# Local attention on one Trainium2 core: projections and window tiles in two stages, or in one unrolled stage

## What was changed

The two stages become one, fully unrolled: at step i every engine does its part of unit i, i-1, i-2 and so on, in a fixed order. The projections are written into the A banks, between the uses of the same banks for the transposed queries and keys and for the output. The copy of the values moves from VectorE to ScalarE. The inverse norm is made per unit by GpSimd, as max and power -0.5, instead of one square root on ScalarE and one reciprocal on VectorE for all. The values of the current window are read from a ring of three in place, without the copy by DMA; keys have two buffers. The weights of attention are loaded one stage earlier (in `local_start`, and in the MLP of the layer before), and all engines that use them wait for all 11 loads.

```diff
@@ engine streams of the old stages
-                with pool.Fori(0, SEQ_TILES) as c:
-                    for b in range(BATCH):
-                        pool.wait_ge(qkv_ready[b], c)
-                        pool.tensor_copy(hs[b][:], sh.hT[:, b, bass.ds(c * P, P)]).then_inc(staged[b], 1)
...
-                act.activation(norm[:], norm[:], ACT.Sqrt).then_inc(root, 1)
...
-                step(dve.tensor_scalar(norm[:], norm[:], D_NORM_MIN, None, ALU.max))
-                step(dve.reciprocal(t.rnorm[:], norm[:]))
@@ weights
-                sp.wait_ge(wo_loaded, 16)
-                m.sync_load(sp, d, layer)
+                w.sync_load(sp, d, 0)            # local_start
...
+                if out is None:                  # local_mlp
+                    w.sync_load(sp, d, layer + 1)
@@ sync: values
+                for u in range(D_UNITS):
+                    b, c = u % BATCH, u // BATCH
+                    sp.wait_ge(pv_done[b], c)
+                    sp.wait_ge(v_copied[b], c + 1)
+                    if c:
+                        sp.dma_start(v_before[b][0:D_WINDOW], v_tile(b, c - 1)[D_WINDOW:]).then_inc(v_moved[b], 16)
+                    sp.dma_start(v_before[b][D_WINDOW:], v_tile(b, c)[0:D_WINDOW]).then_inc(v_moved[b], 16)
+                    if u == 6:
+                        m.sync_load(sp, d, layer)
@@ gpsimd
+                def sines(b, c):
+                    pool.wait_ge(qk_copied[b], c + 1)
+                    pool.wait_ge(qkT_ready[b], c)
...
+                def powers(b, c):
+                    total = norm[:, BATCH * c + b, :]
+                    pool.wait_ge(summed[b], c + 1)
+                    pool.tensor_scalar(total, total, D_NORM_MIN * D_NORM_MIN, None, ALU.max).then_inc(norm_ready[b], 1)
+                    pool.wait_ge(norm_ready[b], 2 * c + 1)
+                    pool.tensor_tensor(total, total, power[:], ALU.pow).then_inc(norm_ready[b], 1)
...
+                for i in STEPS_TO_END:
+                    at(move_keys, i - 3)
+                    at(norms, i - 2)
+                    at(powers, i - 1)
+                    at(sines, i)
@@ tensor
+                def project_qk(b, c):
...
+                    if c >= 2:
+                        pe.wait_ge(q_copied[b], c - 1)
+                        pe.wait_ge(k_copied[b], c - 1)
+                    for k in range(2):
+                        mm = pe.matmul(A[b][:, k, :], hT[:, b, c * P:(c + 1) * P], w.wqkv[:, k * D_INNER:(k + 1) * D_INNER],
+                                       start=True, stop=True)
+                    mm.then_inc(qk_ready[b], 1)
+
+                def project_v(b, c):
+                    pe.wait_ge(squared[b], c + 1)
+                    pe.wait_ge(qk_copied[b], c + 1)
+                    pe.matmul(A[b][:, 1, :], hT[:, b, c * P:(c + 1) * P], w.wqkv[:, 2 * D_INNER:],
+                              start=True, stop=True).then_inc(v_ready[b], 1)
...
+                for i in STEPS_TO_END:
+                    at(project_qk, i)
+                    at(project_v, i - 1)
+                    at(turn_out, i - 6)
+                    at(turn_probs, i - 5)
+                    at(scores, i - 4)
+                    at(turn_qk, i - 3)
+                    at(weigh, i - 5)
+                    at(project, i - 6)
@@ scalar
+                for i in STEPS_TO_END:
+                    at(copy_qk, i)
+                    at(copy_probs, i - 5)
+                    at(square, i)
+                    at(copy_keys, i - 3)
+                    at(copy_queries, i - 3)
+                    at(exponents, i - 4)
+                    at(copy_v, i)
+                    at(copy_out, i - 5)
@@ vector
+                for i in STEPS_TO_END:
+                    at(maxima, i - 4)
+                    at(less_maxima, i - 4)
+                    at(outputs, i - 5)
+                    at(sum_squares, i)
+                    at(cosines, i - 1)
+                    at(add_output, i - 6)
+                    at(rotate, i - 1)
```

More of the change, by code:

```diff
@@ L1479, in stage_local, with local_start @@
         g.first = s.sb("first", [P, P])
-        local_start(nc, g, d, r, mask)
+        w = AttentionWeights(s)
+        local_start(nc, g, d, r, mask, w)
         for layer in range(D_DEPTH):
[L1482 to L1488, removed]
+            with Scope(nc, f"mw{layer}") as t:
+                m = MlpWeights(t)
+                local_attention(nc, g, d, r, mask, w, m, layer)
+                local_mlp(nc, g, d, r, w, m, layer, out if layer == D_DEPTH - 1 else None)
+def local_start(nc, g, d, r, mask, w):
     with Scope(nc, "ls") as s:
@@ L1509, in _ @@
                 ln.vector_apply(dve, g.x, r)
[L1512 to L1556, removed]
 class MlpWeights:
@@ L1594, in sync_load @@
         sp.dma_start(self.b2[:], d["L1_ffn_b2"][layer].partition_broadcast(P)).then_inc(self.loaded, 16)
-def local_attention(nc, g, d, r, mask, m, layer):
-    with Scope(nc, f"la{layer}") as s:
[L1599 to L1609, removed]
@@ L1724, in local_windows, with __init__, sync_load, wait @@
-def local_windows(nc, g, r, mask, t, m, layer):
-    with Scope(nc, f"lw{layer}") as s:
+class AttentionWeights:
+    LOADS = 11
+    def __init__(self, s):
+        self.wqkv = s.sb("wqkv", [DIM, 3 * D_INNER])
+        self.wo = s.sb("wo", [P, D_PAIRS, DIM])
+        self.turn = s.sb("turn", [P, SEQ_TILES, 2, 2, D_HEAD])
+        self.params = s.sb("params", [P, 2, 2, D_HEAD])
+        self.loaded = s.sem("att_loaded")
+    def sync_load(self, sp, d, layer):
+        for k in range(3):
+            cols = slice(k * D_INNER, (k + 1) * D_INNER)
+            sp.dma_start(self.wqkv[:, cols], d["L1_ffn_wqkv"][layer][:, cols]).then_inc(self.loaded, 16)
+        sp.dma_start(self.turn[:], d["c_local_turn"]).then_inc(self.loaded, 16)
+        for n, name in enumerate(("q", "k")):
+            row = d[f"L1_ffn_{name}_scale"][layer]
+            sp.dma_start(self.params[:, 0, n, :], row.partition_broadcast(P)).then_inc(self.loaded, 16)
+            sp.dma_start(self.params[:, 1, n, 0:D_HALF], row[D_HALF:].partition_broadcast(P)).then_inc(self.loaded, 16)
+            sp.dma_start(self.params[:, 1, n, D_HALF:], row[0:D_HALF].partition_broadcast(P)).then_inc(self.loaded, 16)
+        sp.dma_start(self.wo[:], d["L1_ffn_wo"][layer].rearrange("(k p) c -> p k c", p=P)).then_inc(self.loaded, 16)
+    def wait(self, eng, layer):
+        eng.wait_ge(self.loaded, 16 * self.LOADS * (layer + 1))
@@ L1728, in per_sequence, with local_attention @@
+D_UNITS = BATCH * SEQ_TILES
+D_QK_RING, D_V_RING = 2, 3
+def local_attention(nc, g, d, r, mask, w, m, layer):
+    with Scope(nc, f"la{layer}") as s:
         def per_sequence(name, shape):
             return [s.sb(f"{name}{b}", shape) for b in range(BATCH)]
+        hT = s.sb("hT", [DIM, BATCH, SEQ + 1])
+        qk = s.sb("qk", [P, BATCH, D_QK_RING, 2, D_HEADS, D_HEAD])
+        v = s.sb("v", [P, BATCH, D_V_RING, D_HEADS, D_HEAD + 1])
+        squares = per_sequence("squares", [P, 2 * D_HEADS, D_HEAD])
+        norm = s.sb("norm", [P, D_UNITS, 2 * D_HEADS])
+        power = s.sb("power", [P, 2 * D_HEADS])
@@ L1745, in each @@
             return s.sems(name, BATCH)
+        zeroed = s.sem("zeroed")
+        turned_h = s.sem("turned_h")
+        low = s.sem("low")
+        high = s.sem("high")
+        table_done = s.sem("table_done")
+        qk_ready = each("qk_ready")
+        squared = each("squared")
+        qk_copied = each("qk_copied")
+        v_ready = each("v_ready")
+        v_copied = each("v_copied")
+        v_moved = each("v_moved")
+        summed = each("summed")
+        norm_ready = each("norm_ready")
         sin_done = each("sin_done")
@@ L1750, in local_windows @@
         qkT_ready = each("qkT_ready")
+        q_copied = each("q_copied")
+        k_copied = each("k_copied")
         keys_moved = each("keys_moved")
-        qkT_copied = each("qkT_copied")
         s_ready = each("s_ready")
@@ L1757, in local_windows @@
         pT_copied = each("pT_copied")
-        v_moved = each("v_moved")
         pv_done = each("pv_done")
@@ L1765, in local_windows, with at, v_tile, qk_tile @@
         vstep = s.sem("vstep")
-        VSTEPS = 3 * BATCH
+        GROUPS = TILES // 4
+        ORDER = (0, 2, 1, 3)
+        ZEROED = 5
+        STEPS_TO_END = range(D_UNITS + 9)
+        def at(work, u):
+            if 0 <= u < D_UNITS:
+                work(u % BATCH, u // BATCH)
+        def v_tile(b, c):
+            return v[:, b, c % D_V_RING, :, :]
+        def qk_tile(b, c):
+            return qk[:, b, c % D_QK_RING, :, :, :]
         with s.block() as block:
@@ L1770, in _ @@
             def _(sp):
-                with sp.Fori(0, SEQ_TILES) as c:
-                    for b in range(BATCH):
-                        parts = ((v_before[b][0:D_WINDOW], t.v[D_WINDOW:, b, bass.ds(c, 1), :, :]),
-                                 (v_before[b][D_WINDOW:], t.v[0:D_WINDOW, b, bass.ds(c + 1, 1), :, :]),
```

(202 more changed lines are left out.)

191 lines of the change are left out of this document (40 added, 151 removed).

## What the kernel has to compute

```python
def _layer(x, wqkv, qs, ksc, wo, lg, lb, w1, b1, w2, b2):
    h = shift_token(x)
    q, k, v = jnp.split(h @ wqkv, 3, axis=-1)
    q, k, v = (to_heads(q), to_heads(k), to_heads(v))
    q = l2norm(q) * qs                  # t / clip(norm(t), 1e-12)
    k = l2norm(k) * ksc
    q, k = rotary_xpos(q, k)            # q * cos * scale + rotate_half(q) * sin * scale, ...
    o = local_attention(q, k, v)        # each window of 64 attends to itself and the one before
    x = x + o.transpose(0, 2, 1, 3).reshape(b, n, INNER) @ wo
    h = layernorm(shift_token(x)) * lg + lb
    a, g = jnp.split(h @ w1 + b1, 2, axis=-1)
    return x + (a * gelu(g)) @ w2 + b2
```

## Where the time went without the edit

| quantity | value |
|---|---|
| time, median of 3 runs | 1228.61 us (1227.81 to 1230.62) |
| profiled execution: own time, span in the trace | 1235.97 us, 1234.2 us |
| busy over the span: TensorE, VectorE, ScalarE, GpSimd | 80%, 58%, 48%, 25% |
| mean granted TensorE clock | 0.897 of full speed |
| local start, first layer (start of its first and of the next stage's first instruction) | 737.7 to 747.8 us |
| first layer: projections | 747.8 to about 801 us |
| first layer: windows | 802 to about 941 us |
| first layer: MLP | 942 to 988 us |
| sum of squares on VectorE (line 1711), one | 1220 ns |
| copy of the values on VectorE (line 1708), one | 692 ns |
| square, and copy of queries and keys, on ScalarE (lines 1695, 1696), one | 1023, 1019 ns |

### One profiled run, no edit

The page is one execution under the profiler, slowest core; times in us unless marked ns, Lnnn a source line. Parts: engine busy times, 40 slices in busy tenths (PEclk is TensorE's granted clock), DMA queues, the critical chain, the costliest instruction groups (busy, mean ns, idle before and its releaser), DMA issues. The chain is left out here.

```text
span 1234.2 us, 21872 instructions
## 1 busy us (share of the span) xinstructions
PE 985.8 (80%) x7914; PEld 642.9 (52%) x7914; DVE 719.1 (58%) x1254; ACT 596.0 (48%) x857; POOL 309.2 (25%) x435
## 2 busy tenths in 40 slices
PE   5458888888699999997838747748887995688878
PEld 4222333322567777775538743337775642467755
DVE  3778888870321111114658846768884557788744
ACT  2305677678244443433767434625553255354532
POOL 0002222224000000000007911176640112666302
PEclk8858999999699999997869978969997988799979
DMA  4421110004000000000000002012220022022201
GB/s 137 127 78 47 35 28 2 2 2 138 2 1 1 0 0 0 0 0 18 1 0 0 1 21 73 19 43 79 69 75 14 1 72 54 25 81 69 70 1 35
DMA packets 33904, 43.82 MB, mean 36 GB/s; under 512 B 10414, under 2 KB 19758, under 8 KB 33582
## 3 DMA queue, kind: packets, MB, share of 16 engines
q1 hardware_dynamic: 31764, 38.83, 11.0%
q10 hardware_dynamic: 2080, 4.19, 1.1%
HBM read 21.58 MB, written 4.19 MB: 21 GB/s over the span
## 5 line engine op out<-in xcount | busy, mean ns | idle before, releaser
L639 ACT ACTIVATE hd_probs<-hd_ring 128x1024 f32<-128x1024 f32 (+1 forms) x192 | 147.8, 816 | 85.4 <-PE hd_ring L572 83.2
L837 PEld LDWEIGHTS moe_ps<-early_moe_w,moe_hidden 128*128 128x128 f32 x1024 | 133.2, 192 | 57.5 <-issue 57.1
L881 ACT ACTIVATE moe_hidden<-moe_ps,moe_b 128x512 f32<-128x512 f32 x128 | 87.9, 687 | 129.6 <-PE moe_ps L826 129.6
L925 DVE SCALAR_TENSOR_TENSOR all_x<-moe_ps,moe_weight,all_x 128x128 f32 x128 | 36.0, 344 | 186.4 <-PE moe_ps L837 186.4
L837 PE MATMUL moe_ps<-early_moe_w,moe_hidden 128*128 128x128 f32 x1024 | 133.6, 275 | 0.0
L826 PE MATMUL moe_ps<-moe_xT,early_moe_w 128*128 x256 | 131.8, 602 | 0.0
L657 DVE TENSOR_REDUCE hd_block_max<-hd_ring 128x2 f32<-128x1024 f32 x96 | 115.8, 1219 | 14.9 <-PE hd_ring L551 8.0
L551 PE MATMUL hd_ring<-att_ka,att_qa 48*128 48x512 bf16 (+3 forms) x384 | 66.4, 360 | 35.6 <-PEq L57 19.5
L589 PE MATMUL hd_ot<-hd_probs,hd_v_pad 128*32 128x512 f32 (+3 forms) x768 | 84.2, 515 | 3.9 <-POOL hd_probs L522 3.0
L1789 POOL TENSOR_TENSOR lw_turned<-la_qk,la_turn 128x512 f32 (+1 forms) x64 | 82.1, 1306 | 20.8 <-POOLq L57 20.0
L1683 PE MATMUL lq_ps<-lq_wqkv,lq_hs 128*128 128x512 f32 x192 | 84.6, 603 | 3.1 <-POOL lq_hs L1661 3.1
(11 more groups left out here) (329 smaller groups left out, 2069.4 us busy)
## 6 DMA issues: line engine op xcount, KB each, us to landing
lw_v_before<-la_v SPq DMA_DIRECT2D x64, 130.0 KB, 2.3
lw_v_now<-la_v SPq DMA_DIRECT2D x32, 260.0 KB, 2.4
att_parts<-prj_parts SPq DMA_DIRECT2D x24, 128.0 KB, 2.4
att_qa<-att_parts SPq DMA_DIRECT2D x96, 32.0 KB
early_moe_w<-L_ffn_W ACTq DMA_DIRECT2D x1, 2048.0 KB
la_turn<-c_local_turn SPq DMA_DIRECT2D x2, 1024.0 KB, 6.4
att_ka<-att_parts SPq DMA_DIRECT2D x16, 96.0 KB
lq_wqkv<-L_ffn_wqkv SPq DMA_DIRECT2D x6, 256.0 KB
```

Source lines behind the costliest of these rows:

```text
L639: act.activation(probs[:, n // 2 % A_PROBS, :, p, 0:w], ring[:, buf, :, 0:w], ACT.Exp).then_inc(free[buf], 1)
L837: mm = pe.matmul(ps[:, EO + e % 2, tl * P:(tl + 1) * P], hidden[:, k % 4, tl * P:(tl + 1) * P], g.moe_w2[:, e, c, :], start=(c == 0 and tl ...
L881: act.activation(hidden[:, k % 4, :], ps[:, k % 4, :], ACT.Gelu_apprx_tanh, bias=b1[:, e, c:c + 1]).then_inc(gelu_done[k % 4], 1)
```

## Timing with the edit

Change in run time: -1.5%.

The kernel after the change took 1212.03 us (median of 4 runs, 1209.19 to 1218.08), beside 1229.61 us (median of 4) of the kernel before: ratio 0.9854, 95% interval 0.9811 to 0.9897. It is faster by 17.6 us; forecast were 60.

The account below looks back on a forecast made before the run. TensorE was to bound the merged loop at 8.95 us a tile, taken as 9.2 a step; 165 us a layer instead of 193.5, with some 3 us from earlier weights, made 1228.6 - 60 = 1169 us, range 1152 to 1193.

Parts of the forecast that it names:

- 4.7 and a small power: GpSimd's work per tile in the merged loop: 4.7 us plus a power given no duration.
- a reserve: VectorE in the merged loop: 7.4 us of work a tile, leaving 1.5 us spare under TensorE's 8.95.
- 21 until the first scores: Start of a layer's attention: 5 us of transposes, then about 16 until the first scores.
- 12 of 9.2 us and three short ones: Steps after the first scores: 12 full at 9.2 us, three without projections at 7, 131 us together.
- 13 for the tail: End of a layer's attention: the 13 us tail of the kernel before, taken as unchanged.
- The 16 us of that run-in: Start of a layer's attention, after 5 us of transposes: about 16 us until the first scores.
- TensorE's term: Merged tile loop: TensorE as the new limit, 6.35 + 2.6 = 8.95 us a tile.
- The earlier weights: Second layer, where the first tiles wait: loading attention weights earlier gives some 3 us.
- The strongest way to the other side: Merged loop: in-order queues of four engines form a ring, steps 12 us, kernel about 1241 us; slower given 0.03.
- The milder form: Merged loop: VectorE and GpSimd slow each other, steps 10 us, kernel 1187 us; called likelier, no number given.

Follow-up runs that it names:

- the four runs of that kernel: The kernel after the change with the three loads of the stage ahead issued before the 11 weight loads: median of four 1207.35 us (1198.88 to 1215.04), ratio 0.9807.

## Looking back

### Why the prediction was wrong

The prediction said faster, and that held; its size, 60 us, did not: 17.6 us were measured, and the time, 1212.0 us, lies above the range of 1152 to 1193.

**The main cause.** In the merged stage GpSimd, not TensorE, sets the pace: in six units of the loop it was busy in 58.59 of 59.09 us, at 9.85 us a unit, while TensorE worked 53.42. Two things fill it. One is the power -0.5 of the inverse norm, 2.93 us a unit on only 128x16 values. The other is 1.9 us a unit in which GpSimd stands still behind VectorE. GpSimd's own work, 8.0 us a unit, would by itself have stayed below TensorE's 8.9; it takes both to pass it. With the power left out the kernel took 1169.4 us (0.9477 of the kernel before, against 0.9854 with it), the step fell to 8.7 us, and TensorE was busy in 60.00 of 60 us.

**The step that failed** is the sum of GpSimd's work a unit, "4.7 and a small power". "Small" had no row behind it: no power on GpSimd stood in the trace of the kernel before. It measured 2.93 us, and its cost goes by the column: on 8 columns 1.67 us. GpSimd's own work is thus 2.5 (sines) + 1.9 (product with the inverse norm) + 0.4 (copy of the keys) + 0.25 (max) + 2.9 (power) = 8 us a unit, not 5.

**The turns of VectorE and GpSimd** were counted on the wrong engine. The prediction gave VectorE a reserve and let its rotation be slowed; it did not add that GpSimd is held up as well. GpSimd's product with the inverse norm took 2.87 us instead of 1.90, and its max 1.22 instead of 0.25, each because it waited for a VectorE operation with two inputs in SBUF, the on-chip memory. That made 9.85 us out of 8. With VectorE's add cut to one element, and all of GpSimd's instructions kept, the step fell to 8.87 us and the kernel to 1188.7 us.

**Step and run-in.** Forecast for a layer's attention were 165 us: 21 until the first scores, 131 for the steps behind them (12 of 9.2 us and three short ones), 13 for the tail. Measured in the first layer were 31.3, 140.4 and 12.5, together 184.3 (183.4 in the second layer). So of the 19 us that are missing in a layer, 10 lie ahead of the first scores, where GpSimd is also the limit at 9.4 us a unit, and 9 in the steps. The two layers make 38 of the 43 us by which the kernel's forecast fell short; the late start of the first layer adds 3.5.

**Not all of it is the power.** Without the power the first layer's attention took 160.6 us, less than the 165 forecast, but as 26.5 + 121.3 + 12.8. The steps were forecast 10 us too long, and the run-in stayed 5.5 us longer than its 21. The 16 us of that run-in between the transposes and the first scores had no working behind them, and what holds these 5.5 us was not isolated. That the kernel without the power took just the forecast 1169 us is therefore luck in part: two errors of opposite sign.

**TensorE's term**, 8.95 us a unit, was near: 53.42 us in six units are 8.90, and without the power the step was 8.7 us, with TensorE never idle and a granted clock of 1.00 of full speed (2.4 GHz), as in the loop before.

**The earlier weights.** Some 3 us were forecast for the second layer. It gained 11.7 us where the first gained 10.0, 1.7 us more, and little of that is the weights. In the second layer of the kernel before, TensorE waited only 0.52 us for them, as this line of its weight loads shows:

```profile
995.58 0.34 PEld L1683 LDWEIGHTS lq_ps<-lq_wqkv,lq_hs 128*128 128x128 f32 x1 [0.52 <-DMA lq_wqkv<-L_ffn_wqkv]
```

What made its first projections slower than the first layer's was the granted clock, 0.69 of full speed from 992 to 999 us against 1.00 from 751 to 757. In the first layer the earlier weights cost time: the stage ahead waits for three loads that now queue behind 2 MB of weights, so it ended 5.0 us after VectorE's last normalisation instead of 0.7. With those three loads issued first the gap was 0.7 us again; in the time of the whole kernel this gain was smaller than the spread.

**The strongest way to the other side**, a ring of hand-offs that makes steps of 12 us, did not come: the same queues in the same order ran at 8.7 us a step when the power was gone. The milder form, steps of 10 us because VectorE and GpSimd slow each other, was right in the step (9.85) and in half of its reason, but it was priced at 1187 us: it left out the power, and with it the longer run-in.

**Where the gain came from.** Projections and windows of a layer took 194.3 and 195.1 us as two stages and 184.3 and 183.4 as one, 21.7 us in all. In the first layer the first scores came 31.3 us into the attention instead of 71.9, 40.6 us earlier, since neither the projections of all units nor the stretch in which TensorE waited for the first rotations stands ahead of them; from the first scores to the last it then took 140.4 us instead of 108.3, 32.1 us more, and the tail was 1.5 us shorter. The gain is the difference of these. The late start of the first layer gives back 3.5 us; the MLP stages cancel within 0.1 us.

### What to carry to other kernels

When a change moves stages into one pipeline, add up every engine's work for one unit, and leave no new operation in that sum without a duration; one that is cheap by its size can be the longest on its engine. Where a VectorE operation with two SBUF inputs can fall together with a GpSimd operation that reads SBUF, add the wait to both engines' sums, since the order of issue decides which of them pays (here 1.9 us a unit on GpSimd). Forecast the stretch until the pipeline is full from rows too: here it missed by as much as the steps did. A prefetch put ahead of a stage's own loads in the same queue delays the end of that stage.

### What the runs showed of the hardware that was not expected

- GpSimd's power costs by the column of elements: 2.93 us for 128x16, 1.67 us for 128x8, beside 1.90 us for a product over 128x1024.
- The pipeline has two steady orders with the same instructions. If the cosine product on VectorE is issued 0.2 us ahead of GpSimd's product with the inverse norm, that one is blocked and the step is 9.85 us; if it comes 0.2 us behind, VectorE is blocked instead and the step is 8.87 us. Each order, once it was there, lasted through the steady steps of its layer. The difference was 10 us in one layer, and the four runs of that kernel spread over 16 us. The Trainium skill, "SBUF — State Buffer", section "Who interferes with whom", says that the order of issue, and not the operation, decides which engine is blocked; the two traces agree.
- A slower TensorE stood ahead of the faster order. The one layer of six that ran at 8.87 us a step had a mean granted clock of 0.58 of full speed from 790 to 794 us, as its pipeline filled, and the transposes of a unit took 1.94 us instead of 1.06; VectorE came later by that, issued its cosine product 0.05 us behind the product that it otherwise blocks, and the short order held from there on. That this tips a layer is read from one trace and not tried by a run.
